# ScalarE widens the reciprocals of the first attention, and each stage of a gated two-layer block normalizes the next stage's first tokens

## The diff under test

In A, `widen` becomes one ScalarE copy for each tile, the reciprocal is written in the order in which that copy reads it, the chunks of steps -2 and -1 move to steps 2 and 8, and `whole_bias` moves from step -1 to step 0 behind `shift`. Two new tiles outlive the stages: `head` (512 tokens) and `ahead` (1024 tokens). A normalizes the first 512 tokens of its own output into `head`, F does the same for C in its last block (`twice_normed` covers C's double normalization), and C normalizes the first 1024 tokens into `ahead` for E. The next stage starts with the transposes of that tile. In C the first keys and values go to another PSUM tile, and `wq` is loaded first and the tokens after `wv`. F's loop is cut into a first pair of blocks, a loop over two pairs and a last pair.

```diff
-CHUNK_STEPS = (-5, -4, -2, -1, 1, 3, 4, 5, 6, 7, 9, 11, 12, 13, 15, 17, 19, 20, 21, 23, 25, 27)
+CHUNK_STEPS = (-5, -4, 1, 2, 3, 4, 5, 6, 7, 8, 9, 11, 12, 13, 15, 17, 19, 20, 21, 23, 25, 27)
...
+def twice_normed(own, eng, var, v_eps, half, y):
+    own.step(eng.tensor_scalar(v_eps, var, 1.0 + EPS, EPS * EPS, ALU.mult, ALU.add))
...
 # first_attention
+            def widen(T):
+                act.wait_ge(d_r, T + 1)
+                if T >= RS:
+                    act.wait_ge(e_r, (T - RS) // 2 + 1)
+                act.activation(r_wide[:, T % RS, :, :], spread(rsum[:, T % RS, :].unsqueeze(2), 2, dh),
+                               ACT.Copy).then_inc(p_wide, 1)
...
                 if 0 <= T + 2 < TILES:
                     exp(T + 2)
+                if 0 <= T < TILES:
+                    widen(T)
...
-                if not odd and 0 <= n + 3 < NP and n + 3 != 1:
+                if not odd and 0 <= n + 3 < NP + HEAD and n + 3 != 1:
                     layer_norm(n + 3)
...
-                if p < PB and b < B:
+                if p < PB and 0 <= PB * b + p < NP + HEAD:
                     ln_stats(PB * b + p)
...
 # cross_attention
-            for n in range(PB):
-                load_x(n)
...
+            load_w(2, wq_raw, wqT)
             load_ctx(0)
             load_w(0, wk, wkT)
...
-            load_w(2, wq_raw, wqT)
             load_w(1, wv, wvT)
+            for n in range(PB):
+                load_x(n)
...
+                        each = head[:, 2 * n + t, :] if n < HEAD else xn[:, n % 2, t, :]
+                        mm = pe.transpose(ps_m[:, 0, at:at + TOK], each[:, c * P:(c + 1) * P], ident[:, :])
...
+                    to = xn[:, n % 2, t, :] if n < NP else ahead[:, 2 * (n - NP) + t, :]
...
 # feed_forward
-            pe.wait_ge(ln, 1)
-            x_transpose(0)
+            x_transpose(head)
...
-                        layer_norm(b + 1, 1 - u_)
+                        layer_norm(b, 1 - u_, head if last else xn)
...
 # self_attention
-            for q in range(NQ):
-                sp.dma_start(x0[:, 2 * q:2 * q + 2, :], xp_src[0, q]).then_inc(x0_in[q], 16)
             load_w(0)
...
             for q in range(NQ):
-                pe.wait_ge(ln0, q + 1)
-                x_transpose(x0n[:, 2 * q:2 * q + 2, :], lambda i: banks[4 + q][:, i * TOK:(i + 1) * TOK]
+                x_transpose(head[:, 2 * q:2 * q + 2, :], lambda i: banks[4 + q][:, i * TOK:(i + 1) * TOK]
```

More of the change, by code:

```diff
@@ L289, in _ @@
                 load_chunk(i)
-            for dst, src in ((vbias[:, :], bv.rearrange("(c p) -> p c", p=P)),
+            for dst, src in ((vbias[:, :], bv),
                              (obias[:, :], spread(bo.rearrange("(a n) -> a n", a=1), 0, P))):
-                sp.dma_start(dst, src, allow_slow_non_contiguous=True).then_inc(s_wide, 16)
+                sp.dma_start(dst, src).then_inc(s_wide, 16)
             load_w(3, wo, woT)
@@ L681, in _ @@
                 n, odd = divmod(T, 2)
-                if T % 8 == 0 and 1 <= (T + 8) // 8 < B:
+                if T % 8 == 0 and 1 <= (T + 8) // 8 <= B:
                     root((T + 8) // 8)
-                if T % 8 == 1 and 1 <= (T + 8) // 8 < B:
-                    offset((T + 8) // 8)
                 if 0 <= T + 2 < TILES:
                     fold(T + 2)
-                if 0 <= T < TILES:
-                    widen(T)
                 if odd and 0 <= n < NP:
@@ L695, in _ @@
                     round_chunk(CHUNK_AT[T])
+                if T == -3:
+                    pool.wait_ge(s_wide, 32)
+                    for c in range(C):
+                        ins = pool.tensor_tensor(vb_wide[:, c, :], ones[:, :], spread(vbias[:, c:c + 1], 1, P), ALU.mult)
+                    ins.then_inc(s_vb, 1)
         @block.vector
@@ L723, in ln_stats @@
                     whole_root(mv0, rs0).then_inc(root_pair, 1)
-                if p < PB - 1:
+                pairs = PB if b < B else HEAD
+                if p < pairs - 1:
                     return
@@ L728, in ln_stats @@
                     dve.wait_ge(ln, PB * (b - 1))
-                for t in range(2 * PB):
+                for t in range(2 * pairs):
                     ins = dve.bn_aggr(mv[:, b % 2, t, :], stats[:, t, :])
-                    if t < 2 * PB - 1 or b == 0:
+                    if t < 2 * pairs - 1 or b == 0:
                         own.link(ins)
@@ L823, in _ @@
                     shift(T + 2)
+                if T == 0:
+                    whole_bias()
                 if 0 <= T + 1 < TILES:
@@ L839, in _, with cross_attention @@
             dve.wait_ge(d_inexact, 1)
-def cross_attention(nc, ident, gate, x_src, x_dst, ctxT, wqT, wkT, wvT, woT, bias, ln2, H, tag, setup=None):
+def cross_attention(nc, ident, gate, x_src, x_dst, ctxT, wqT, wkT, wvT, woT, bias, ln2, H, head, ahead, tag, setup=None):
     B, _, S = ctxT.shape
@@ L860, in cross_attention @@
     XR = 12
+    HEAD = 2
+    AHEAD = PB
     xs = x_src.rearrange("(n t p) d -> n p t d", t=2, p=P)
@@ L890, in cross_attention @@
         negmax = sb("negmax", [P, H])
+        warm = sb("warm", [P, 1])
         rsum = sb("rsum", [P, 2, H])
@@ L913, in passes, with k_place, v_place @@
             return split_passes(a, b) if SPLIT else ((a[0], b[0]),)
+        def k_place(b, c):
+            return ps_m[:, 0, c * S:(c + 1) * S] if b else ps_t[:, 0, c * S:(c + 1) * S]
+        def v_place(b):
+            return ps_m[0:S, MB - 1, 0:HD] if b else ps_t[0:S, 1, 0:HD]
         def place(h):
@@ L1004, in v_proj @@
                     pe.wait_ge(s_w[1], 16)
-                pe.wait_ge(q_made, PB * b + 1)
+                if b:
+                    pe.wait_ge(q_made, PB * b + 1)
                 for k in range(DC):
-                    mm = pe.matmul(ps_m[0:S, MB - 1, 0:HD], cx[:, b % 2, k, :], wv[:, k, :], start=k == 0,
+                    mm = pe.matmul(v_place(b), cx[:, b % 2, k, :], wv[:, k, :], start=k == 0,
                                    stop=k == DC - 1)
@@ L1011, in x_transpose @@
             def x_transpose(n):
-                pe.wait_ge(ln, n + 1)
+                if n >= HEAD:
+                    pe.wait_ge(ln, n - HEAD + 1)
                 if n == 0 and setup:
                     pe.wait_ge(s_ident, 1)
-                if n % PB == 0:
+                if n % PB == 0 and n:
                     pe.wait_ge(k_made, n // PB + 1)
-                elif n % PB == 1:
+                elif n % PB == 1 and n > 1:
                     pe.wait_ge(v_made, n // PB + 1)
-                else:
+                elif n:
                     pe.wait_ge(q_made, n)
@@ L1065, in p_transpose @@
                     pe.wait_ge(t_out, u - 1)
+                elif u == 1:
+                    pe.wait_ge(v_made, 1)
                 for j in range(4):
@@ L1111, in out_proj @@
                 mm.then_inc(e_y, 1)
+            x_transpose(0)
             if ln2:
@@ L1142, in _ @@
                     k_proj((T + 5) // 8)
-                if (T + 3) % 8 == 0 and 0 <= (T + 3) // 8 < B:
+                if (T + 3) % 8 == 0 and 1 <= (T + 3) // 8 < B:
                     v_proj((T + 3) // 8)
+                if T == -2:
+                    v_proj(0)
         @block.scalar
@@ L1217, in _ @@
                 act.wait_ge(s_kbias, 1)
+            x_evacuate(0)
+            act.wait_ge(s_warm, 1)
+            act.activation(warm[:, :], warm[:, :], ACT.Exp)
             if ln2:
@@ L1240, in _ @@
                     k_evacuate((T + 5) // 8)
-                if not odd and 0 <= n + 3 < NP:
+                if not odd and HEAD <= n + 3 < NP + AHEAD:
                     layer_norm(n + 3)
@@ L1297, in _ @@
                 n, odd = divmod(T, 2)
-                if (T + 8) % 8 < 3 and 0 <= (T + 8) // 8 < B:
+                if (T + 8) % 8 < 3 and 0 <= (T + 8) // 8 <= B:
                     root((T + 8) // 8, (T + 8) % 8)
@@ L1325, in ln_stats @@
                 var, r = mv[:, b % 2, :, 1], rs[:, b % 2, :, :]
-                if ln2:
+                if ln2 and b < B:
                     own.step(dve.tensor_scalar(r[:, 0, :], var, 1.0 + EPS, EPS * EPS, ALU.mult, ALU.add))
@@ L1405, in _ @@
                     shift(T + 2)
-                if SPLIT and not odd and 0 <= n + 2 < NP:
+                if SPLIT and not odd and 0 < n + 2 < NP:
                     x_low(n + 2)
-                if SPLIT and T == -6:
+                if SPLIT and T == -12:
+                    x_low(0)
                     dve.wait_ge(s_small, 32)
@@ L1423, in _ @@
                 b, p = divmod(T + 12, 8)
-                if p < PB and b < B:
+                if p < PB and b <= B:
                     ln_stats(PB * b + p)
@@ L1433, in _ @@
                         dve.wait_ge(s_gates, 1)
-                if (T + 3) % 8 == 0 and 0 <= (T + 3) // 8 < B:
+                if (T + 3) % 8 == 0 and 1 <= (T + 3) // 8 < B:
                     v_evacuate((T + 3) // 8)
+                if T == -2:
+                    v_evacuate(0)
```

(78 more changed lines are left out.)

100 lines of the change are left out of this document (38 added, 62 removed).

## The program it belongs to

```python
# x: 4096 tokens x 256 (4 batches of 1024); ctx_1024: 4 x 77 x 256
x = x + tanh(g_xattn[0]) * _L0_xattn_ref(_layernorm(x), ctx_1024, ...)   # 16 heads of 16, softmax over 77
x = x + tanh(g_ffn[0])   * _L0_ffn_ref(_layernorm(x), ...)               # silu(x w1) * (x w2), gelu h1, gelu h2, w3
x = x + tanh(g_xattn[1]) * _L1_xattn_ref(_layernorm(x), ctx_1024, ...)   # normalizes again inside; 8 heads of 64
x = x + tanh(g_ffn[1])   * _L1_ffn_ref(_layernorm(x), ...)               # self attention over 1024 tokens, top 3 of 8 heads
```

## Where the time went without the edit

| | before |
|---|---|
| median of 3 runs | 2011.44 us (2010.49 to 2017.15) |
| the profiled execution, its time / its span | 2020.61 us / 2018.8 us |
| PE, DVE, ACT, POOL busy | 91%, 59%, 54%, 36% |
| mean granted TensorE clock | 0.973 |

### Its profile

One profiled execution on the slowest core, in us unless ns is written; L12 is line 12 of the kernel. 1 busy time (PEld: TensorE's weight loads), 2 busy tenths in 40 slices (PEclk: granted clock), 3 DMA queues, 4 the chain that ended last, 5 costly groups with the idle time before them and its releaser, 6 DMA issues. The chain is left out here.

```text
span 2018.8 us, 60774 instructions
## 1 busy us (share of the span) xinstructions
PE 1842.1 (91%) x26597; PEld 1495.1 (74%) x26597; DVE 1193.1 (59%) x1682; ACT 1083.0 (54%) x1893; POOL 728.4 (36%) x993
## 2 busy tenths in 40 slices
PE   6899779999999999997699986899999999999997
PEld 4666458788887887876678774787778877888775
DVE  7777532432323323242555435887888888888785
ACT  4665333443434444342454533677677767777663
POOL 6878501000010000000333321455555565656452
PEclk9999989999999999999899998999999999999998
DMA  5332100000000000000201004322332233223210
GB/s 176 98 89 57 41 8 1 22 22 1 21 1 22 21 1 22 1 21 32 89 27 35 18 22 136 86 66 61 92 102 61 57 106 92 60 66 116 63 56 29
DMA packets 146460, 105.73 MB, mean 52 GB/s; under 512 B 19960, under 2 KB 142608, under 8 KB 146192
## 3 DMA queue, kind: packets, MB, share of 16 engines
q1 hardware_dynamic: 146192, 101.75, 17.0%
HBM read 76.24 MB, written 25.49 MB: 50 GB/s over the span
## 5 line engine op out<-in xcount | busy, mean ns | idle before, releaser
L2238 ACT ACTIVATE E_prob<-E_ps_s,E_negmax 128x1024 f32<-128x1024 f32 x256 | 284.7, 1114 | 144.5 <-DVE E_negmax L2552 144.1
L2552 DVE TENSOR_REDUCE E_negmax<-E_ps_s 128x1 f32<-128x1024 f32 x256 | 301.5, 1219 | 92.0 <-PE E_ps_s L2057 91.8
L2559 DVE STREAM_TRANSPOSE E_prob<-E_prob 128x1024 f32<-128x1024 f32 x256 | 303.9, 1225 | 23.7 <-ACT E_prob L2238 11.4
L2076 PEld LDWEIGHTS E_ps_o<-E_prob,E_vrep 32*64 32x64 f32 x15872 | 232.7, 131 | 73.3 <-ACT E_part L2264 55.7
L2076 PE MATMUL E_ps_o<-E_prob,E_vrep 32*64 32x128 f32 x15872 | 265.4, 275 | 20.2 <-issue 11.1
L1660 ACT ACTIVATE F_raw<-F_ps,ffn_scales 128x512 f32<-128x512 f32 x128 | 88.1, 688 | 288.3 <-PE F_ps L1570 288.3
L1570 PE MATMUL F_ps<-F_ha,ffn_w_rounded 128*128 128x512 f32 x1024 | 240.5, 396 | 0.0
L1570 PE MATMUL F_ps<-F_hb,ffn_w_rounded 128*128 128x512 f32 x1024 | 240.2, 396 | 0.0
L1570 PEld LDWEIGHTS F_ps<-F_hb,ffn_w_rounded 128*128 128x128 f32 x1024 | 192.8, 188 | 46.1
L1570 PEld LDWEIGHTS F_ps<-F_ha,ffn_w_rounded 128*128 128x128 f32 x1024 | 191.8, 188 | 47.4 <-issue 1.6
L2454 POOL TENSOR_TENSOR E_part<-E_part 128x512 f32<-128x512 f32 x93 | 119.3, 1283 | 255.5 <-ACT E_part L2264 255.5
(11 more groups left out here) (302 smaller groups left out, 3905.4 us busy)
## 6 DMA issues: line engine op xcount, KB each, us to landing
E_vrep<-E_v_all SPq DMA_DIRECT2D x128, 256.0 KB, 3.1
A_w_stage<-in_L_ffn_h_wT SPq DMA_DIRECT2D x16, 512.0 KB, 4.0
E_v_all<-E_vst SPq DMA_DIRECT2D x32, 256.0 KB, 2.2
F_x<-x SPq DMA_DIRECT2D x9, 512.0 KB, 3.7
A_x<-in_x SPq DMA_DIRECT2D x16, 256.0 KB, 5.5
x<-A_x SPq DMA_DIRECT2D x16, 256.0 KB, 2.2
x<-F_x SPq DMA_DIRECT2D x8, 512.0 KB, 2.9
C_x<-x SPq DMA_DIRECT2D x16, 256.0 KB, 5.8
```

The source lines that it names most:

```text
L2076: mm = pe.matmul(low[64 * j:64 * j + 64, g, :], vrep[rows, slot, KB // 4 * (quarter % 2) + k, dh * j:dh * (j + 1)], prob[rows, u % 2, :, j ...
L2238: act.activation(prob[:, s // UT % 2, s % UT, j, :], ps_s[:, j, :], ACT.Exp, bias=negmax[:, at:at + 1], scale=1.0, accum_out=den[:, 2 * c ...
L2552: dve.tensor_reduce(negmax[:, at:at + 1], ps_s[:, j, :], AX.X, ALU.max, negate=True).then_inc(d_max, 1)
L2559: dve.transpose(at, at).then_inc(d_t, 1)
```

## A guess before measuring

The prediction took the three stage seams to be bound by latency, with nothing overlapping. It summed 11 + 9 + 6 + 3 - 1 = 28 us, so 2011.4 becomes about 1983 us, with 1969 to 1994 us in 8 cases of 10.

## On the chip

The edit saved 1.0% of the run time.

The changed kernel takes 1997.8 us (median of 5 runs, 1992.08 to 1998.89) against 2017.15 us (2010.49 to 2017.71) for the kernel before in the same measurement: ratio 0.9899, 95% interval [0.9882, 0.9916], so about 19 us faster. The median of the kernel before was 2011.44 us over the three runs ahead of the prediction, 2017.15 us with two more runs, and 2018.55 and 2019.85 us in the two later measurements; its single runs lie between 2010.49 and 2022.60 us. The two profiled executions differ by more than the medians, 2020.61 against 1992.08 us; what follows first is read from these two.

A forecast was written before the change was run, and what follows sets the result against it.

The forecast's parts named there:

- The seam from A to F: Between A's last residual and F's transposes: with tokens already normalized, the transposes need only the barrier; about 11 us off.
- from C to E: Between C's last residual and E's first products: token loading and normalizing leave the path, weights still arrive and split; about 6 us.
- The seam from F to C: Between F and C's first scores: weights some 6 us earlier, keys, queries, scores following, first values off the path; about 9 us.
- the last term: In A and C: extra loads, statistics and normalizations run on engines with idle time, costing about 1 us.
- the clearer first steps: At the start of A: they save VectorE some 3 us before tile 2.
- GpSimd's freed copies: Inside A: GpSimd loses two 0.292 us copies a tile, ScalarE gains one; little expected, as TensorE is busiest there.
- The feared way to slower: In A: in-order ScalarE's wider copy stretches 32 tiles by 0.58 us, 18.7 us; about 2019 us; chance of slower 0.03.
- F behind its transposes: In F, after its first transposes: what follows them was claimed to be unchanged, with no gain counted.

## Looking back

### Why the prediction was right in direction and off in size

(A, F, C and E are the four stages in order: first attention, feed forward, cross attention, self attention. A seam is the time from the last residual of one stage to the first transposes of F, scores of C or products of E.) The main cause of the gain is what was forecast: the next stage starts with transposes of tokens that are already normalized, and the three seams together fell from 70.4 to 44.0 us in the profiled pair, by 26.4 us. The half of the change that does this, alone, takes the kernel from 2019.85 to 1992.41 us (ratio 0.9862 [0.9843, 0.988]); the other half, which has ScalarE widen A's reciprocals, alone gives 1.0018 [1.0003, 1.0033]. The half with the seams also holds the cut of F's loop, which alone took the kernel from 2018.55 to 2007.72 us; no run took the seams without it, so their own share of the 27.4 us is read from the traces and not from a time. Of the 28 us forecast, 19.4 were measured.

- The seam from A to F was put at 11 us and measured 11.3, from C to E at 6, measured 6.2, and the reading behind them held: the barrier alone is left of the first, and a weight still bounds the other, `wv`, which ScalarE converts ahead of the tokens.
- The seam from F to C was put at 9 us and measured 8.9, in part by luck. The weights were to come some 6 us earlier and came 3.7 us earlier; 3.6 us came from the tokens' transposes, which no longer stand between keys and queries and which the forecast did not name; the first values gave 1.7 us, and they hold up the second tile instead, where 2.5 us are lost again.
- The step that failed is the last term, that the extra loads, statistics and normalizations in A and C run on engines with idle time, for about 1 us. A became 10.5 us longer. The added inverse root, which scales the tokens of the next stage, is 17 small GpSimd operations, 4.9 us, in front of the fold (the sum of a tile's exponentials) on which VectorE and, behind it, TensorE then wait. A lost 7.2 of its 10.5 us from there to its end; with that root left out it lost 0.7 us there and was 5.5 us shorter in all. With the root cut in three A was 2.55 us shorter only, because ScalarE then waited 2.44 us for the last piece. GpSimd's share of 36% of the span hid it: in A before the change, from 45 to 245 us, GpSimd was busy 152.8 of 200 us. In C the same kind of root is cut in three pieces, each in a gap of GpSimd's, and the exponentials of C keep their distance to those of before from the second tile to the last (13.32 to 13.39 us earlier).
- That the clearer first steps save VectorE some 3 us was seen, 4 us at tile 3, and it was lost again at tile 4, where an old root held VectorE for 5.89 us. An earlier start that runs into a wait on something else is worth nothing.
- That little would come from GpSimd's freed copies was right, but it turned into a loss: the half of the change with the ScalarE copy, alone, made A 2.3 us longer. GpSimd now begins its next fold while VectorE gathers the low bits of the weights; that gathering takes 2.17 instead of 1.16 us, and TensorE's pause at each old root grew by 1.05 and 1.36 us. The feared way to slower, a longer tile through the ScalarE copy, did not happen: it takes 0.404 us, and the distance to before stays at 0.97 us from tile 13 to 19 but for one tile.
- A's 10.45 us are nearly told by TensorE: the two old pauses longer by 1.34 and 1.05 us, the new one of 5.48 us, 1.85 us for the products behind it that ran at a reduced clock (5.34 instead of 3.49 us), and 0.7 us for those behind the old pauses (2.78 us each instead of 2.54 and 2.31): 10.4 us.
- What was called unchanged, F behind its transposes, was 5.7 us shorter, a term that was put at nothing and that hid a part of A's loss: the change also takes the last pair of blocks out of the loop. With only that done to the kernel before, F was 4.2 us shorter, and the kernel 2007.72 instead of 2018.55 us.
- The time was also off by its base. The prediction was 28 us below 2011.44, the gain 19.4 us below 2017.15 (24.4 us in a second measurement). So of the 14.4 us between forecast and result, 5.7 are the median of the kernel before, which three runs had put too low, and 8.7 the gain.

Open is why the cut loop alone gave 11 us where F explains 4.2. C takes 235.6 to 238.5 us in the kernels without the added work and 238.0 to 240.5 with it. The 2.0 to 3.7 us that its exponentials lose between the first and the last tile, in every kernel with the moved values (0 to 0.7 us in the two others), cover that; whether the added loads and normalizations in C cost anything beside them is not shown.

### What to carry to other kernels

Work that leaves a seam has to be put into gaps of the stage that takes it up, and those are read from that stage's own windows, not from the profile page's shares of the span. A chain of tiny operations on an in-order engine counts by its whole length, here 4.9 us, when another engine waits for what stands behind it; cut it into pieces that each fit a gap, and let the last piece end before the step that needs it. A step that leaves the path ahead of a mark can come back right behind it, as the first values of C did: compare a few tiles further on, too. Taking work off a helper engine can start its next work earlier, beside something that it slows: look at what it will run against before counting it as gain.

### What the runs showed of the hardware

- A pause of TensorE cost more than itself. In A, TensorE stood still for 5.48 us; the granted clock, 1.00 up to 210 us, averaged 0.75 from 210 to 212, within that pause, and 0.50 to 0.55 from 212 to 218 us, the lower level of 1.2 GHz. In that stretch 18 products took 2.78 us instead of 1.50. With the root cut in three, the products behind a pause of 1.65 us ran at full speed, and behind one of 2.83 us 16 products took 1.91 instead of 1.07 us.
- VectorE's two-input operation on 128x1024 integers takes 1.16 us by itself, and 2.17 us when it starts 0.4 us into a GpSimd fold of 1.5 us; the next GpSimd operation then takes 1.72 instead of 0.86 us. In the changed kernel such an operation starts at 211.06 us beside a fold that ends at 212.14; it ends 1.09 us after it, so it did nearly all of its work behind it, and the fold that starts at 212.22 ends 0.71 us after VectorE's operation. The Trainium skill, SBUF — State Buffer, section "Who interferes with whom", says that a VectorE instruction with two inputs in SBUF contends with a GpSimd instruction that reads SBUF, and calls the port pair that they share an exclusive lock. If the later one waits until the earlier has ended, the two rows would by this take 1.08 and 1.01 us longer; the trace has 1.01 and 0.86, and agrees to within 0.15 us. It holds beyond these rows: in the first two traces 19 of these VectorE operations began beside a GpSimd operation with 0.14 to 1.14 us left, and each took longer by that much, less 0.08 to 0.09 us.
- The same E loop took 769.15 to 780.26 us in eight traces, so a gain of a few microseconds can't be read from the spans of one pair of traces.
- A block of F takes 86.7 us over a loop's turn, 84.5 us inside the loop and 83.2 us in straight code.
